# The record sort: the constant row of the chunk comparisons in a PSUM bank instead of SBUF

### Which function is being tuned?

```python
edge_index = jnp.stack([src, dst])
...
att = seg_softmax(att, col, n)
att_i = seg_softmax(att_i, row, n)
res = (v * att[:, :, None]).reshape(-1, H * DK)
...
agg = jax.ops.segment_sum(res, col, num_segments=n) + jax.ops.segment_sum(res_i, row, num_segments=n)
```

### What was edited?

The sort stage gets a tile of its own in a PSUM bank that the stage left free. Once, ahead of the first chunk, VectorE copies the f32 constant row into it. The two comparisons `lo_h` and `hi_h` then read the constant row from PSUM (f32) instead of from SBUF (f16). Their other operand, what they write and the order of the work are as they were.

```diff
             ps_g = psum(ctx, "ps_g", [P, 2, 512])
+            ps_lane = psum(ctx, "ps_lane", [P, 512])
...
+            lane_put, = sems("lane_put")
...
-                    dve.tensor_tensor(lo_h[:, s], lane_h[:].unsqueeze(1).broadcast_to([P, CC, P]),
+                    dve.tensor_tensor(lo_h[:, s], ps_lane[:, 0:P].unsqueeze(1).broadcast_to([P, CC, P]),
                                       lo.unsqueeze(2).broadcast_to([P, CC, P]), ALU.is_equal).then_inc(hot_ready, 1)
-                    dve.tensor_tensor(hi_h[:, s], lane_h[:, 0:NB].unsqueeze(1).broadcast_to([P, CC, NB]),
+                    dve.tensor_tensor(hi_h[:, s], ps_lane[:, 0:NB].unsqueeze(1).broadcast_to([P, CC, NB]),
                                       hi.unsqueeze(2).broadcast_to([P, CC, NB]), ALU.is_equal).then_inc(hot_ready, 1)
...
+                dve.tensor_copy(ps_lane[:, 0:P], lane[:, 0:P]).then_inc(lane_put, 1)
                 low_rows(At(0, 0))
                 low_rows(At(0, 1))
+                dve.wait_ge(lane_put, 1)
                 hots(At(0, 0))
```

### What did one profiled run look like?

How to read it: one execution, slowest core, us unless ns; L and a number is a source line. 1 busy time by engine, 2 the same in 40 slices (tenths; PEclk the granted TensorE clock), 3 DMA queues, 4 the chain that set the end, 5 groups by cost and what they waited for, 6 DMA issues and landing times. The chain is left out here.

```text
span 4102.5 us, 60954 instructions
## 1 busy us (share of the span) xinstructions
PE 2507.8 (61%) x12450; PEld 1457.8 (36%) x12451; DVE 2125.3 (52%) x4636; ACT 1233.1 (30%) x4692; POOL 1857.6 (45%) x1918
## 2 busy tenths in 40 slices
PE   1902355555266666666666478886887238099991
PEld 0401244444122222222222254444333225089991
DVE  3319755555155555555555577777777345411112
ACT  0200133333133322323233247753665001033330
POOL 3130377777657777777777513321333330400004
PEclk9955555555577877778778669996999675599995
DMA  8323111111156666666666836642555522155553
GB/s 277 136 87 138 48 44 49 49 49 44 55 176 210 204 206 201 208 203 203 207 203 209 141 87 178 175 127 83 173 174 174 202 87 93 64 189 180 179 178 99
DMA packets 436047, 593.97 MB, mean 145 GB/s; under 512 B 103915, under 2 KB 366944, under 8 KB 435457
## 3 DMA queue, kind: packets, MB, share of 16 engines
q1 hardware_dynamic: 355074, 364.76, 29.1%
q0 software_dynamic: 80912, 228.52, 18.5%
HBM read 410.41 MB, written 182.62 MB: 145 GB/s over the span
## 5 line engine op out<-in xcount | busy, mean ns | idle before, releaser
L1427 PE MATMUL ps_key<-xn,key_hot 128*128 128x260 f32 x1760 | 584.3, 433 | 83.0 <-DVE acc L1404 64.2
L1154 PE MATMUL ps_dst<-tab,node_hot 128*128 x880 | 608.6, 856 | 9.8 <-ACT xn L1095 9.8
L966 POOL DMA_INDIRECT messages_to_src<-xn,slot_st x440 | 428.8, 975 | 227.8 <-issue 142.0
L711 POOL DMA_INDIRECT edge_records<-rec_st,place x416 | 467.9, 1125 | 126.8 <-issue 126.8
L956 POOL DMA_INDIRECT kv<-node_rows,row_st x440 | 421.4, 958 | 145.4 <-issue 133.7
L1404 DVE TENSOR_TENSOR acc<-acc,ps_key 128x260 f32 x880 | 374.2, 425 | 157.4 <-PE ps_key L1427 105.0
L1427 PEld LDWEIGHTS ps_key<-xn,key_hot 128*128 128x128 f32 x1760 | 267.0, 190 | 399.9 <-DVE acc L1404 291.6
L1154 PEld LDWEIGHTS ps_dst<-tab,node_hot 128*128 128x128 f32 x880 | 236.0, 282 | 375.4 <-issue 375.3
L1095 ACT COPY xn<-ps_dst 128x384 f32<-128x384 f32 x220 | 105.2, 478 | 769.0 <-DVE prod L1027 769.0
L1017 DVE TENSOR_TENSOR ps_dst<-ps_dst,emb 128x128 f32<-128x128 f32 x220 | 64.8, 295 | 495.8 <-PE ps_dst L1154 495.2
L1140 PE MATMUL ps_rt<-ident,rec_group 128*32 128x128 f32 x110 | 34.0, 309 | 430.2 <-ACT rec_group L1059 421.1
(11 more groups left out here) (365 smaller groups left out, 4919.8 us busy)
## 6 DMA issues: line engine op xcount, KB each, us to landing
w<-in_L_ffn_W SPq DMA_DIRECT2D x57, 1024.0 KB, 5.0
messages_to_dst<-kv SPq DMA_DIRECT2D x110, 512.0 KB, 4.0
xn<-messages_to_dst SPq DMA_DIRECT2D x110, 512.0 KB, 3.7
xn<-messages_to_src SPq DMA_DIRECT2D x110, 512.0 KB, 3.6
lo_row<-lo_rows SPq DMA_DIRECT2D x52, 512.0 KB
rel_row<-rel_rows SPq DMA_DIRECT2D x110, 128.0 KB, 4.4
kvq_by_type<-qkv POOLq DMA_DIRECT2D x43, 252.0 KB, 2.3
w<-in_L_ffn_W SPq DMA_DIRECT2D x1, 8192.0 KB
```

The lines of the kernel that those rows point to most:

```text
L711: pool.indirect_dma_start(rec_dram[:, :], bass.IndirectOffsetOnAxis(ap=place[:, s, j:j + 1], axis=0), rec_st[:, s, j, :], None).then_inc(s ...
L966: pool.indirect_dma_start(to_src_dram[:, :], bass.IndirectOffsetOnAxis(ap=slot_st[:, s, g:g + 1], axis=0), msg[:, s, g, :], None).then_inc ...
L1154: last = pe.matmul(ps_dst[:, g, 0:ROW], node_hot[:, h, g, :], tab[:, ds(at[g], 1), :].rearrange("p o c -> p (o c)"), start=True, stop=True)
L1427: pe.matmul(ps_key[:, g, 0:d.MSG], key_hot[:, a.slot(2), g, :], ring[:, a.slot(4), g, :], start=True, stop=True).then_inc(summed, 1)
```

### What were the times without the change?

| | |
|---|---|
| time before, median of 3 | 4105.96 us (4099.78 to 4109.89) |
| the profiled execution | 4104.15 us, span 4102.5 us |
| granted TensorE clock, mean | 0.748 |
| TensorE matmuls | 2507.8 us busy (61%) |
| VectorE | 2125.3 us busy (52%) |
| GpSimd | 1857.6 us busy (45%) |
| ScalarE | 1233.1 us busy (30%) |

### Faster or slower?

The edit saved 1.6% of the run time.

The changed kernel takes 4040.47 us (median of 4 runs, 4037.03 to 4041.45) against 4107.02 us before (median of 4): a ratio of 0.9836, 95% interval 0.9825 to 0.9848, 66.6 us less. The profiled execution after took 4041.43 us, its span is 4039.7 us, the mean granted clock 0.751.

A forecast was written before the change was run, and what follows sets the result against it. The prediction took GpSimd's scatters to pace the record sort; removing 52 x 1.30 = 68 us of delay gave 4106 - 68 = 4038 us. It forecast 4042 us, range 4030 to 4075, with chance 0.87 of faster.

The forecast's parts named there:

- GpSimd is the pace, and what shortens a scatter shortens the kernel.: Record sort: GpSimd's 416 scatters, 1125 ns each and 0.30 us apart, fill the whole chunk loop, 594.7 us.
- The delay comes from the two reads of SBUF.: Record sort: `lo_h`'s two SBUF reads hold up two scatters a chunk by 1.30 us; the row in PSUM ends it.
- The writes: Record sort: VectorE's writes cause the delay, not the second read; no scatter gets shorter, time stays about 4106 us.
- the f32 column still in SBUF: Record sort: the column left in SBUF causes the delay; no scatter gets shorter, time stays about 4106 us.
- VectorE is no slower from PSUM.: Record sort: VectorE's own time hardly matters; `lo_h` takes at most 0.6 us more, within the loop's 3.4 us wait.
- The bound of 2.9 us: Most that `lo_h` would take reading PSUM, at the 1.42 ns a column of `picked`.
- The sum, 52 x 1.30 = 68 us.: Record sort: 1.30 us of scatter delay in each of 52 chunks goes, less one copy well under 1 us.
- If `lo_t`, which the change leaves alone, causes the 0.37 us of the first scatter, 52 x 0.37 = 19 us stay.: Record sort: `lo_t` overlaps the 1.33 us scatter; if it causes that one's 0.37 us, less is gained: 4057 us.
- the longer time of 4057 us: Kernel time forecast if `lo_t` causes the 0.37 us of the 1.33 us scatter, so that 19 us stay.
- The gain reaches the end.: Barriers around the sort stage hand its gain to the kernel's end: 4106 - 68 = 4038 us.

### Why was the prediction right?

The main cause: in the record sort GpSimd issues scatters without a break and sets the pace, and before the change one scatter beside each of the 52 `lo_h`, a VectorE comparison with both operands in SBUF, was held up by it, by 1.29 us on average, 67.0 us in all. With one operand in PSUM no scatter is held, and the kernel went from 4107.0 to 4040.5 us.

- *GpSimd is the pace, and what shortens a scatter shortens the kernel.* Right. The scatters' time fell by 67.9 us (63.3 us in the chunks, 4.6 us in the padding rows ahead of them), the kernel's by 66.6 us. With a further comparison of 2.28 us a chunk on VectorE, one operand in PSUM, the kernel stayed at 0.9837 of the time before, against 0.9836 for the change alone. So these 2.28 us of VectorE a chunk aren't on the path.
- *The delay comes from the two reads of SBUF.* Right for `lo_h`, as far as one can see from VectorE's side. With the row as f32 in SBUF the kernel was back at 4101.6 us (ratio to before 0.9994), so it isn't the type. With the row left in SBUF and the other operand of `lo_h` in PSUM it took 4034.7 us (0.9841), so either operand may be moved. An extra comparison with both operands in SBUF brought the delay back (4098.9 us). The writes, which the prediction named as one way to no gain, were the same in all of these; the f32 column still in SBUF, the other, stayed there in the changed kernel, and no scatter was held by `lo_h`. The Trainium skill, page "SBUF — State Buffer", section "Who interferes with whom", says that a VectorE instruction with two SBUF inputs contends with a GpSimd instruction that reads SBUF, and that the order of issue decides which one waits. The traces agree on the first. On the second they agree for GpSimd, whose scatters are held by 1.29 us when they start behind `lo_h` and stay at 0.96 us when they start ahead of the extra comparison; but `lo_h` was not seen to wait for a scatter ahead of it, since it never took more than 2.29 us. That section of the Trainium skill also tells of a probe in which `tensor_tensor` didn't stall DMA; here it stalled indirect DMAs, which take their places from a tile in SBUF, and no run here has a plain DMA from GpSimd beside it.
- *VectorE is no slower from PSUM.* Right: `lo_h` took 2282 ns before and 2280 ns after. The bound of 2.9 us was wide. It was held against ScalarE's wait of 3.4 us a chunk; VectorE's own wait for the count was longer, 245.5 us in 51 waits, 4.8 us each.
- *The sum, 52 x 1.30 = 68 us.* That the total fits is luck: two errors in it cancel. The prediction added the delays of two scatters of one chunk, 0.37 and 0.93 us, and put both down to `lo_h`. Over the whole stage the first kind, a scatter that overlaps `lo_t`, the comparison ahead of `lo_h`, is longer by 0.16 us on average, and the change leaves it (0.14 us after); the second kind, behind `lo_h`, is longer by 1.29 us. One chunk gave a fair sum and a wrong split. And the 24 padding scatters ahead of the chunks, with their 4.6 us, weren't counted.
- *If `lo_t`, which the change leaves alone, causes the 0.37 us of the first scatter, 52 x 0.37 = 19 us stay.* `lo_t` did cause it: that scatter ended 0.82 us after `lo_t`'s end, as the held ones do behind `lo_h`. But the size was that of one chunk; what stays of `lo_t` in all chunks is about 7 us, on 51 scatters, so the longer time of 4057 us didn't come.
- *The gain reaches the end.* Right to about 1 us by the medians. In the two profiled executions the last scatter begins 67.0 us and the first gather of the next stage 67.2 us earlier, and the span is 62.8 us shorter; the 4 us between aren't explained, and the runs of one kernel lie 4 us apart and more.

### What carries over to other kernels?

Where GpSimd's indirect DMAs set the pace, look in the timeline for ones that are longer than their median, and at which VectorE instruction they start behind: a long instruction with both tensors in SBUF costs the path what it holds up, here 1.29 us a chunk, though VectorE itself was busy for only 320.9 of the 593 us of the chunks. Moving either operand to a free PSUM bank removed it, at the same VectorE time. Price such a delay over all instructions of the stage, not from one chunk, since where the two engines meet varies from chunk to chunk.

### What did the runs show of the hardware?

The delay isn't in proportion to the overlap. A scatter that starts behind `lo_h` ended 0.82 to 0.84 us after the end of `lo_h` in all 52 cases (663.23 against 662.40, for one), however long it had waited. One that starts ahead isn't held by such a comparison: with an extra one in each chunk, both operands in SBUF, all 52 scatters that began 0.19 to 0.92 us ahead of it took 0.95 to 0.96 us. It follows from the ends of the held scatters that the 400 columns of `hi_h`, right behind `lo_h`, added nothing to them; whether the row had to leave SBUF for `hi_h` too was not tried. Which step of a scatter stands waiting, the read of its places or something else, these runs don't show.

Two tensors in SBUF aren't the only form that holds a scatter. `lo_t`, which reads one tensor from SBUF at 2048 columns in 0.75 us, does so as well, and at two places. Scatters that began while it ran and were held ended 0.82 to 0.84 us after it, like those behind `lo_h`. Scatters that began 0.12 to 0.41 us ahead of it ended 0.12 us after it (1.14 us for the one at 720.98, with `lo_t` beginning at 721.25 and ending at 722.00): there is a later step that `lo_t` holds and `lo_h` does not. And `lo_t` itself waits when a scatter is further on. Before the change a scatter that began 0.48 us ahead kept its 0.96 us, and `lo_t` took 0.97:

```profile
613.45 0.96 POOL L711 DMA_INDIRECT edge_records<-rec_st,place  x1 [0.31 <-issue]
613.93 0.97 DVE L740 TENSOR_SCALAR lo_t<-lo_row,lane_col 128x2048 f16<-128x2048 f16 x1
```
